# A mixture-of-experts stage inside a two-layer vision block: fp32 down matmuls become three f32r products

### What does this kernel compute?

```python
def _moe(tokens, router_w, w1, b1, w2, b2):
    logits = tokens @ router_w.T
    probs = softmax(logits, axis=-1)
    rw, re = top_k(probs, 2)
    rw = rw / maximum(rw.sum(-1, keepdims=True), 1e-12)
    combine = zeros((N, E)).at[arange(N)[:, None], re].set(rw)
    out = tokens
    for e in range(E):
        h = gelu(tokens @ w1[e] + b1[e], approximate=False)
        y = h @ w2[e] + b2[e]
        out = out + combine[:, e:e + 1] * y
    return out
...
x = x + _L0_conv_ref(_ln_c(x), ...)
t = _to_tokens(x)
t = t + _L0_ffn_ref(_ln_t(t), ...)
x = _from_tokens(t, x)
x = x + _L1_conv_ref(_ln_c(x), ...)
t = _to_tokens(x)
t = t + _L1_ffn_ref(_ln_t(t), ...)
```

### What does the change do?

The gated values `hs` are split: ScalarE casts them to f32r (`hhi`), running two units ahead of the down product, and VectorE subtracts to get the low part (`hlo`). The down weights are split too, ahead of the stage, as the up weights were (`whi` and `wlo` now hold both matrices). The down product is then the same three f32r products as the up product and waits for the low part. GpSimd's branch is not taken, since `on_dve` always returns True. The second layer's weights load earlier, and 18 instead of 12 warming matmuls run ahead of the first expert stage.

```diff
--- before.py
+++ after.py
@@ -49,6 +49,7 @@
 GATES_AT = 4
 ROWS_AT = 8
 LAG = 3
+SPLIT = 2
 
 
 def program(nc, x_d, wq_d, wv_d, bqv_d, dft_d, syn_d, ident_d, identb_d, sel_d, rout_d, w_d, b1_d, b2_d, pick_d,
@@ -69,8 +70,8 @@
         XN = sb("XN", [P, T, C])
         CT = sb("CT", [P, N])
         wraw = sb("wraw", [P, 2, E, C])
-        whi = sb("whi", [P, E, C], f32r)
-        wlo = sb("wlo", [P, E, C], f32r)
+        whi = sb("whi", [P, 2, E, C], f32r)
+        wlo = sb("wlo", [P, 2, E, C], f32r)
         ident = sb("ident", [P, P])
         identr = sb("identr", [P, P], f32r)
         identb = sb("identb", [P, P], bf16)
@@ -128,6 +129,8 @@
             clo = sb("clo", [P, N], f32r, on=experts)
             hg = sb("hg", [P, AHEAD, MW], on=experts)
             hs = sb("hs", [P, 4, MW], on=experts)
+            hhi = sb("hhi", [P, 4, MW], f32r, on=experts)
+            hlo = sb("hlo", [P, 4, MW], f32r, on=experts)
             combT = sb("combT", [K9 * E, N], bf16, on=experts)
         diff = ctx.enter_context(ExitStack())
         stepc = sb("stepc", [P, 5, N], on=diff)
@@ -172,8 +175,8 @@
         logit_done, gap_ready, gate_ready, comb_ready = (sem("logit_done"), sem("gap_ready"), sem("gate_ready"),
                                                          sem("comb_ready"))
         combT_done, combT_act, combT_dve = sem("combT_done"), sem("combT_act"), sem("combT_dve")
-        moe = [{k: sem(f"{k}{l}") for k in ("up_done", "spread_done", "gelu_done", "hs_ready",
-                                            "acc_done", "acc_ready", "acct_done", "res_done", "x_out")}
+        moe = [{k: sem(f"{k}{l}") for k in ("up_done", "spread_done", "gelu_done", "hs_ready", "hi_ready", "lo_dve",
+                                            "lo_pool", "acc_done", "acc_ready", "acct_done", "res_done", "x_out")}
                for l in range(2)]
         bnv_ready, bnstd, bn_ready, taps_ready = sem("bnv_ready"), sem("bnstd"), sem("bn_ready"), sem("taps_ready")
         flo_ready = sem("flo_ready")
@@ -225,6 +228,12 @@
         def btile(b, k):
             return B[b][:, P * k:P * (k + 1)]
 
+        def on_dve(u):
+            return True
+
+        def lo_count(u, dve):
+            return sum(on_dve(k) == dve for k in range(u + 1))
+
         def mcol(g):
             return slice(EDGES[g], EDGES[g + 1])
 
@@ -259,7 +268,7 @@
             sp.dma_start(wraw[:, :, :, :], w_d[0]).then_inc(ld_w, 16)
             for dst, src in ((sel[:, :, :], sel_d), (rout[:, :, :], rout_d), (b1[:, :, :], b1_d)):
                 sp.dma_start(dst, src).then_inc(ld_moe, 16)
-            sp.wait_ge(moe[0]["acc_done"], MG)
+            sp.wait_ge(wsplit, 1)
             sp.dma_start(wraw[:, :, :, :], w_d[1]).then_inc(ld_w, 16)
             ov = out_d.rearrange("(t p) c -> p t c", p=P)
             for g in range(MG):
@@ -272,7 +281,7 @@
         def _(pool):
             def split_weights(l):
                 pool.wait_ge(whi_ready, l + 1)
-                nc.gpsimd.tensor_tensor(wlo[:, :, :], wraw[:, 0, :, :], whi[:, :, :].bitcast(f32),
+                nc.gpsimd.tensor_tensor(wlo[:, :, :, :], wraw[:, :, :, :], whi[:, :, :, :].bitcast(f32),
                                         SUB).then_inc(wsplit, 1)
 
             def residual(l):
@@ -280,6 +289,16 @@
                 pool.wait_ge(ln_act, G * (2 * l + 2))
                 for t in (slice(0, T // 2), slice(T // 2, T)):
                     nc.gpsimd.dma_start(flat(X[:, t, :]), flat(XN[:, t, :]), accum_op=ADD).then_inc(moe[l]["res_done"], 16)
+
+            def moe_pool(l):
+                m = moe[l]
+                residual(l)
+                for u in range(UNITS):
+                    if not on_dve(u):
+                        w = width(u // E)
+                        pool.wait_ge(m["hi_ready"], u + 1)
+                        nc.gpsimd.tensor_tensor(hlo[:, u % 4, 0:w], hs[:, u % 4, 0:w],
+                                                hhi[:, u % 4, 0:w].bitcast(f32), SUB).then_inc(m["lo_pool"], 1)
 
             nc.gpsimd.memset(warm[:, 0:1], 1.0).then_inc(warm_set, 1)
             nc.gpsimd.memset(ones[:, :], 1.0)
@@ -334,7 +353,7 @@
                 pool.wait_ge(mul_ready, g + 1)
                 nc.gpsimd.tensor_tensor(flat(X[:, gtile(g), :]), flat(X[:, gtile(g), :]), value[:, gcol(g)],
                                         ADD).then_inc(x1_ready, 1)
-            residual(0)
+            moe_pool(0)
 
             def fold(c, dst, src, done):
                 nc.gpsimd.dma_start(pslot(c, dst), pslot(c, src), accum_op=ADD).then_inc(done, 16)
@@ -355,7 +374,7 @@
                 sides(k)
             pool.wait_ge(pd_row, CH * STEPS)
             split_weights(1)
-            residual(1)
+            moe_pool(1)
 
 
         @block.scalar
@@ -402,7 +421,7 @@
                 act.wait_ge(ld_w, 16 * (l + 1))
                 if l:
                     act.wait_ge(moe[0]["x_out"], MG)
-                nc.scalar.copy(whi[:, :, :], wraw[:, 0, :, :]).then_inc(whi_ready, 1)
+                nc.scalar.copy(whi[:, :, :, :], wraw[:, :, :, :]).then_inc(whi_ready, 1)
 
             def moe_act(l):
                 m = moe[l]
@@ -421,6 +440,11 @@
                     act.wait_ge(m["up_done"], u + 1)
                     nc.scalar.activation(hg[:, u % AHEAD, 0:w], B[4 + u % 2][:, 0:w], ACT.Gelu,
                                          bias=b1[:, l, u % E:u % E + 1]).then_inc(m["gelu_done"], 1)
+
+                def high(u):
+                    w = width(u // E)
+                    act.wait_ge(m["hs_ready"], u + 1)
+                    nc.scalar.copy(hhi[:, u % 4, 0:w], hs[:, u % 4, 0:w]).then_inc(m["hi_ready"], 1)
 
                 def evac(g):
                     act.wait_ge(m["acc_done"], g + 1)
@@ -434,10 +458,13 @@
                 rows_out()
                 for u in range(ROWS_AT, AHEAD):
                     gelu(u)
+                for u in range(SPLIT):
+                    high(u)
                 for u in range(UNITS):
                     if u + AHEAD < UNITS:
-                        act.wait_ge(m["hs_ready"], u + 1)
                         gelu(u + AHEAD)
+                    if u + SPLIT < UNITS:
+                        high(u + SPLIT)
                     if u % E == 1 and u > E:
                         evac(u // E - 1)
                 evac(MG - 1)
@@ -688,6 +715,12 @@
                     dve.wait_ge(m["spread_done"], u + 1)
                     tt(hs[:, u % 4, 0:w], hg[:, u % AHEAD, 0:w], sbank(u)[:, 0:w], MUL).then_inc(m["hs_ready"], 1)
 
+                def low(u):
+                    w = width(u // E)
+                    dve.wait_ge(m["hi_ready"], u + 1)
+                    tt(hlo[:, u % 4, 0:w], hs[:, u % 4, 0:w], hhi[:, u % 4, 0:w].bitcast(f32),
+                       SUB).then_inc(m["lo_dve"], 1)
+
                 def add_out(g):
                     t = mtiles(g)
                     if g == 0:
@@ -705,10 +738,13 @@
                     rows_out(g)
                 for u in range(UNITS):
                     gate(u)
+                    if u >= 1 and on_dve(u - 1):
+                        low(u - 1)
                     if u > E and u % E == 4:
                         add_out(u // E - 1)
                     if u > E and u % E == 6 and l == 0:
                         stat(u // E - 1)
+                low(UNITS - 1)
                 add_out(MG - 1)
                 if l == 0:
                     link(stat(MG - 1))
@@ -974,7 +1010,7 @@
                         pe.wait_ge(clo_ready, G * l + -(-EDGES[g + 1] // GN))
                     if u >= 2:
                         pe.wait_ge(m["gelu_done"], u - 1)
-                    exact(B[4 + u % 2][:, 0:width(g)], whi[:, e, :], wlo[:, e, :], chi[:, mcol(g)],
+                    exact(B[4 + u % 2][:, 0:width(g)], whi[:, 0, e, :], wlo[:, 0, e, :], chi[:, mcol(g)],
                           clo[:, mcol(g)], True, True).then_inc(m["up_done"], 1)
 
                 def down(u):
@@ -985,8 +1021,12 @@
                         if g >= 2:
                             pe.wait_ge(m["acc_ready"], g - 1)
                         mmul(acc, b2b[:, l, :], combT[:, mcol(g)], start=True, stop=False)
-                    pe.wait_ge(m["hs_ready"], u + 1)
-                    last = mmul(acc, wraw[:, 1, e, :], hs[:, u % 4, 0:w], start=False, stop=e == E - 1)
+                    if on_dve(u):
+                        pe.wait_ge(m["lo_dve"], lo_count(u, True))
+                    else:
+                        pe.wait_ge(m["lo_pool"], lo_count(u, False))
+                    last = exact(acc, whi[:, 1, e, :], wlo[:, 1, e, :], hhi[:, u % 4, 0:w], hlo[:, u % 4, 0:w],
+                                 False, e == E - 1)
                     if e == E - 1:
                         last.then_inc(m["acc_done"], 1)
 
@@ -1076,7 +1116,7 @@
             pe.wait_ge(qmax_done, G)
             keep_warm(16, 2)
             pe.wait_ge(x1_ready, G - 1)
-            keep_warm(12)
+            keep_warm(18)
             to_ch(1)
```

### Where does the old version spend its time?

One profiled execution on the slowest core, in us unless ns is written; L12 is line 12 of the kernel. 1 busy time (PEld: TensorE's weight loads), 2 busy tenths in 40 slices (PEclk: granted clock), 3 DMA queues, 4 the chain that ended last, 5 costly groups with the idle time before them and its releaser, 6 DMA issues.

```text
span 439.5 us, 5569 instructions
## 1 busy us (share of the span) xinstructions
PE 412.9 (94%) x1984; PEld 299.7 (68%) x1984; DVE 331.3 (75%) x576; ACT 188.0 (43%) x464; POOL 80.4 (18%) x103
## 2 busy tenths in 40 slices
PE   0899988999999999998999999999999998999996
PEld 0686885666656899996756666666666696566653
DVE  4954878444456899997999999999999778433443
ACT  1636067343423998571113322233222467444330
POOL 4609710000000000002132223332333201000000
PEclk9999999999999999999999999999999999999998
DMA  8500005000002000003677788777977405000001
GB/s 241 143 1 1 1 6 104 1 0 0 1 0 96 2 1 0 1 0 65 109 126 132 140 149 155 131 130 137 163 144 133 83 1 107 2 18 0 25 18 48
DMA packets 14413, 28.77 MB, mean 65 GB/s; under 512 B 1892, under 2 KB 6959, under 8 KB 14071
## 3 DMA queue, kind: packets, MB, share of 16 engines
q0 software_dynamic: 7776, 22.02, 27.6%
q1 hardware_dynamic: 6092, 6.24, 4.8%
q10 hardware_dynamic: 522, 0.21, 0.2%
HBM read 5.26 MB, written 1.18 MB: 15 GB/s over the span
## 4 chain that ended last, share of the span: by engine, by line
PE 79%; DVE 13%; ACT 4%; issue 2%; DMA 1%; SPq 0%; DVEq 0%
PE B L1136 24%; PE B L989 14%; PE B L1093 10%; PE B L918 5%; PE B L968 3%; PE B L921 3%; PE B L923 3%; PE B L922 3%; DVE prod L866 3%; PE B L1143 2%; PE B L1144 2%; PE B L933 2%; PE B L1028 1%; DVE stats L591 1%; PE B L950 1%
## 5 line engine op out<-in xcount | busy, mean ns | idle before, releaser
L1136 PE MATMUL B<-prod,ident 128*128 128x384 f32 x240 | 84.7, 491 | 2.0 <-DVE prod L866 1.8
L689 DVE TENSOR_TENSOR hs<-hg,B 128x460 f32<-128x460 f32 (+1 forms) x80 | 49.5, 633 | 49.0 <-PE B L968 48.9
L422 ACT ACTIVATE hg<-B,b 128x460 f32<-128x460 f32 (+1 forms) x80 | 51.4, 645 | 62.2 <-PE B L923 55.2
L989 PE MATMUL B<-hs,wraw 128*128 128x460 f32 (+1 forms) x160 | 73.9, 549 | 0.0
L340 POOL DMA_DIRECT2D prod<-prod x40 | 33.9, 847 | 212.7 <-DVE prod L866 204.6
L1136 PEld LDWEIGHTS B<-prod,ident 128*128 128x128 f32 x240 | 43.9, 189 | 32.6 <-DVE prod L866 8.2
L1093 PE MATMUL B<-fstack,taps 128*128 128x384 f32 x288 | 52.9, 344 | 0.0
L1093 PEld LDWEIGHTS B<-fstack,taps 128*128 128x128 f32 x288 | 52.0, 188 | 0.0
L866 DVE TENSOR_TENSOR prod<-hA,stepc 128x2304 f32<-128x2304 f32 (+1 forms) x20 | 42.5, 2156 | 4.9 <-issue 3.8
L866 DVE TENSOR_TENSOR prod<-hB,stepc 128x2304 f32<-128x2304 f32 (+1 forms) x20 | 42.5, 2156 | 1.0 <-ACT hB L550 0.3
L918 PE MATMUL B<-ident 128*128 128x128 f32 x324 | 42.6, 284 | 0.0
(11 more groups left out here) (179 smaller groups left out, 625.7 us busy)
## 6 DMA issues: line engine op xcount, KB each, us to landing
prod<-prod POOLq DMA_DIRECT2D x40, 384.0 KB, 4.2
XN<-XN POOLq DMA_DIRECT2D x10, 384.0 KB, 4.5
X<-XN POOLq DMA_DIRECT2D x4, 576.0 KB, 6.6
wraw<-w_in SPq DMA_DIRECT2D x2, 1024.0 KB, 9.2
X<-x_in SPq DMA_DIRECT2D x6, 192.0 KB, 4.9
dft<-dft_in SPq DMA_DIRECT2D x1, 850.5 KB
out<-X SPq DMA_DIRECT2D x3, 256.0 KB, 2.3
syn<-syn_in SPq DMA_DIRECT2D x1, 567.0 KB
```

The costliest lines, as they stand in the source:

```text
L422: nc.scalar.activation(hg[:, u % AHEAD, 0:w], B[4 + u % 2][:, 0:w], ACT.Gelu, bias=b1[:, l, u % E:u % E + 1]).then_inc(m["gelu_done"], 1)
L689: tt(hs[:, u % 4, 0:w], hg[:, u % AHEAD, 0:w], sbank(u)[:, 0:w], MUL).then_inc(m["hs_ready"], 1)
L989: last = mmul(acc, wraw[:, 1, e, :], hs[:, u % 4, 0:w], start=False, stop=e == E - 1)
L1136: ins = mmul(B[g][:, 0:GN], ident[:, :], pslot(c, k)[:, h:h + GN], start=False, stop=last)
```

### How long did it take before?

| | value |
|---|---|
| median of 3 runs | 442.24 us (441.36 to 442.36) |
| profiled execution | 441.34 us, span 439.5 us |
| PE (TensorE matmul) busy | 412.9 us, 94% |
| PEld (weight load) busy | 299.7 us, 68% |
| DVE (VectorE) busy | 331.3 us, 75% |
| ACT (ScalarE) busy | 188.0 us, 43% |
| POOL (GpSimd) busy | 80.4 us, 18% |
| mean granted TensorE clock | 0.997 |

### Did it help?

New time over old: 1.0049, so close to no change.

The changed kernel takes 443.57 us (median, 442.25 to 445.90) against 441.36 us (440.68 to 445.94) for the kernel before, timed on the same chip: a ratio of 1.0049, 95% interval 1.003 to 1.0068. It is slower, by about 2.2 us. The forecast was 437.3 us. A ratio is always against executions of the kernel before from the same series (median 441.48 us for the first four experiments, 441.16 us for the last two); it is worked out from single executions and is not the quotient of the medians.

What follows compares the result with a forecast made beforehand. TensorE was taken to bound both expert stages while up matmuls run, VectorE the last ten units. The sum -10.5 + 4.6 + 0.8 + 0.2 = -4.9 us led from 442.2 to 437.3 us, range 433.8 to 441.5.

Steps and rivals of the forecast that it cites:

- TensorE binds the units with an up product; each gets shorter: Both expert stages: units of 1.59 us shrink by 0.155 to 0.19 us, taken as 0.175, with three down passes at 0.615.
- The first thirty units stay with TensorE throughout: Expert stages: VectorE needs under 1.35 us a unit, below TensorE's 1.43, and two units of lead cover the cast.
- Gain of the first thirty units, 10.5 us in two layers: Expert stages: 30 of 40 units per layer each shrink by 0.175 us, 10.5 us over two layers.
- The last ten units go to VectorE, 4.6 us lost: End of each expert stage: 9.9 us becomes about 12.6 in the first layer, 11.8 in the second; 4.6 lost together.
- Filling the chain before the first down product, 0.4 us a layer: Start of each expert stage: filling the chain adds 0.4 us a layer, 0.8 us in all.
- Splitting twice the weights and six more warming matmuls, 0.2 us: Preparation for the expert stages: the larger weight split and extra warming matmuls together add 0.2 us.
- Nothing here lowers the clock: Expert stages: the clock was granted in full there, and nothing in the change lowers it.
- The strongest way to slower: Expert stages: gate, cast, subtraction without overlap, 1.83 us against 1.59; 80 units add 19 us, 461 us; slower 0.10.

Runs made afterwards that it cites:

- the first four experiments: Changed kernel with: fp32 down product in last ten units, 439.02 us; evacuation ahead of cast, 440.52; only weights' preparation kept, 442.99; tap matrices before bias split, 442.41.
- the last two: Changed kernel with the second layer's weights loaded late, 444.61 us; with fp32 tail (and late load), evacuation ahead of cast and tap matrices first, 435.36 us.

### Why the forecast of a faster kernel was wrong

The forecast was 4.9 us faster; the kernel is 2.2 us slower (443.57 against 441.36 us). A unit is one expert on one of five groups of tokens, forty in each layer; up products run ten units ahead, so the last ten units have only the down product. The step that failed is the gain of the first thirty units of each layer: 10.5 us in both layers were forecast, and the trace has 4.8. The kernel is slower because this small gain is nearly all given back: the work moved onto VectorE binds the last ten units of each layer, which lose 4.0 us. With the fp32 down product kept in the last ten units (no cast and no subtraction there, the second layer's weights loaded late as before) the kernel took 439.02 us, faster than before. The 0.8 us of gain that remain are turned into a loss outside the expert stages: 1.5 us in the first mixer and 1.2 us between the stages. The forecast also started from 442.2 us, the median of three executions; in the series with the changed kernel the kernel before had 441.36.

- **TensorE binds the units with an up product; each gets shorter.** Right, but mis-sized: 0.13 us a unit (1.60 to 1.47), not 0.175. The forecast priced a down product at three times 0.205 us and then took the middle of two readings, 0.155 and 0.19. In the trace three f32r passes took 0.63 us against 0.77 for the fp32 product. Over the 26 ordinary units of the thirty this is 1.2 us a layer missing.
- **The first thirty units stay with TensorE throughout.** Wrong for three units in each layer, those in which TensorE transposes the accumulator of a finished group. ScalarE's queue holds gelu, cast, evacuation in this order, and TensorE's transposes wait for the evacuation; the cast adds about 0.46 us. These units became 0.28 us longer (1.92 to 2.20) where 0.175 less was expected, 1.4 us a layer. With the evacuation put ahead of the cast and nothing else changed they took 1.80 us, and the kernel 440.52 us. The step counted ScalarE's busy time and not the order of its queue.
- **Gain of the first thirty units, 10.5 us in two layers.** It was 4.8. This term failed most, by the two points above: the size of the gain of a unit, and the wait of the transposes.
- **The last ten units go to VectorE, 4.6 us lost.** Right in mechanism: 12.33 and 11.55 us, against 12.6 and 11.8 forecast and 9.94 before. That the size is near is partly luck. The terms as they stand, ten times 1.15 us, 0.69 for an output addition, 0.86 for statistics in the first layer and 0.6 for the last three passes, add up to 13.7 and 12.8 us, a loss of 6.7 and not 4.6. VectorE took 1.09 us a unit, almost without a gap, and it had run ahead: in the first layer only eight multiplications and nine subtractions were left to begin in this stretch.
- **Filling the chain before the first down product, 0.4 us a layer.** The first unit took 0.2 us longer (2.02 us instead of 1.83), and this is part of the 4.8 us above.
- **Splitting twice the weights and six more warming matmuls, 0.2 us.** Wrong: 1.5 us, all of it from the split. GpSimd's split of the weights grew from 2.36 to 4.52 us; this moved a later long instruction of its queue (3.19 us; it ended at 46.69 us before and runs from 45.04 to 48.23 now) over the moment when VectorE takes the larger of two SBUF operands of 48 columns for the mask, on the critical path. That operation took 1.72 us (46.57 to 48.29) instead of 0.21. With only the weights' preparation changed, this stretch was as long (34.43 us against 32.91 before); with GpSimd's long instruction moved ahead of its short ones, 0.94 us came back, and the remaining 0.56 us were three short VectorE instructions (0.94 us instead of 0.38) beside a GpSimd instruction of 0.72 us. The Trainium skill, in SBUF — State Buffer, section Who interferes with whom, says that a VectorE instruction with two SBUF inputs contends with a GpSimd instruction that reads SBUF. By that rule, the trace agrees: the 1.72 us end when GpSimd's instruction does, while VectorE instructions with one operand in PSUM kept their 0.55 us beside GpSimd's 4.52 us.
- **Nothing here lowers the clock.** Not safe. In one execution of the changed kernel with the second layer's weights loaded later the granted clock was half (1.2 GHz) for 6.8 us after TensorE's waits at the end of the ten units, and 2.5 us were lost by it. In the profiled execution of the changed kernel, with the same waits, it stayed full. The executions differ in this: of the 19 of the changed kernel five had a mean granted clock of 0.992 and took 445.04 to 445.90 us, the others had at least 0.998 and took 442.25 to 444.34. With the fp32 down product in the last ten units none of ten executions was below 0.997. The kernel before had it too, in three of 35 executions of one series (0.987, 445.76 to 446.11 us). Where in the kernel the clock fell in these executions is not recorded, and that the waits cause the fall is not shown. It is not what makes the changed kernel slower: without its five executions the median is 443.07 us.
- **The strongest way to slower was named wrongly.** It was gate, cast and subtraction without overlap from unit to unit, 461 us. They overlap: 1.09 us for two VectorE instructions while ScalarE casts. Its sum also took 1.59 us as the old length of all 80 units; with 0.97 for the last twenty it would have been 474.

The stretch between the expert stages, for which the forecast had no term, took 1.2 us more in the profiled execution, nearly all in the diffusion steps, whose instructions the change leaves as they were. The DMA issues of the first of these steps (accumulating DMAs that fold two products together), before first and then after (KB each, median us to landing):

```profile
prod<-prod POOLq DMA_DIRECT2D x4, 384.0 KB, 4.2
```

```profile
prod<-prod POOLq DMA_DIRECT2D x4, 384.0 KB, 4.8
```

The steps wait for these folds. Why they land later stays open. The early load of the second layer's weights is not needed for it: with the late load they took 4.9 us. Across kernels with the same code there, the stretch from the end of the preparation of these steps to the second expert stage took 145.9 to 147.6 us, one profile of each, so a part may be chance.

That the parts named are the right ones is borne out by their sum. With the fp32 down product in the last ten units (and the late load), the evacuation ahead of the cast and GpSimd's order changed, the kernel took 435.36 us, ratio 0.9862 (0.9848 to 0.9876), 8.2 us less than the changed kernel, and the forecast from its parts was 435 to 436.5.

### What carries over to other kernels?

When work moves from the bound engine to a helper, price the stretch where the bound engine has least to do, here the ten units without an up product: there the helper binds, and using the cheaper form of the work only where the bound engine is full keeps the gain. On a helper with spare time, look at what stands behind the new instruction in its queue, since a wait there shows up as a stall of the bound engine. A longer instruction on GpSimd can also cost by where it pushes the next one.

### What did the runs show of the hardware?

- An f32r pass over 460 columns takes about 0.21 us. The fp32 product of as many columns takes 0.77 us, as much as four passes of 0.19 us, the time from the start of a bf16 spread to the next product (127.34 to 127.53). The f32r passes have a weight load of 0.19 us each, the fp32 product two loads in 0.40 us. Three f32r passes (0.63 us) thus save 0.14 us of 0.77 and not a quarter of it, which three equal passes instead of four would save. Whether the weight loads are the reason was not tested.
- A VectorE operation on two SBUF operands of 48 columns took 1.72 us instead of 0.21 beside a GpSimd instruction of 3.19 us.
- In one execution the granted clock fell to half (1.2 GHz) at about 136.9 us, shortly after a wait of TensorE of 0.97 us. In the profiled execution of the changed kernel TensorE had the same wait of 0.97 us, and the clock stayed full.
